# An attention kernel's masks through DRAM, the shift's stores first, and weights, tokens and halo rows in small pieces

**Profiler page.** The page is one execution under the profiler, slowest core; times in us unless marked ns, Lnnn a source line. Parts: engine busy times, 40 slices in busy tenths (PEclk is TensorE's granted clock), DMA queues, the critical chain, the costliest instruction groups (busy, mean ns, idle before and its releaser), DMA issues. The chain is left out here.

```text
span 628.7 us, 12275 instructions; the slowest of 8 cores (617.2 to 628.7 us)
## 1 busy us (share of the span) xinstructions
PE 555.5 (88%) x4579; PEld 218.2 (35%) x4579; DVE 490.3 (78%) x835; ACT 402.0 (64%) x779; POOL 164.6 (26%) x224
## 2 busy tenths in 40 slices
PE   1877868899999889999999999999948899899993
PEld 0523541122223222322223232233214456466652
DVE  3488779989899887999899999994137886886555
ACT  1443110079888876999899999997867588342222
POOL 8233007201220120122012220111023676422221
PEclk9999885579999997999999999999989899999998
DMA  8422920223357484454433554420031000000000
GB/s 218 124 81 84 135 45 15 48 40 62 55 90 163 95 180 84 75 98 86 80 65 57 85 89 74 70 44 10 6 109 61 1 2 1 0 2 35 0 1 33
DMA packets 31872, 40.90 MB, mean 65 GB/s; under 512 B 8707, under 2 KB 22405, under 8 KB 31686
## 3 DMA queue, kind: packets, MB, share of 16 engines
q1 hardware_dynamic: 31174, 39.50, 30.9%
q10 hardware_dynamic: 640, 0.64, 0.5%
HBM read 31.05 MB, written 4.59 MB: 57 GB/s over the span
## 5 line engine op out<-in xcount | busy, mean ns | idle before, releaser
L888 DVE TENSOR_REDUCE mx<-s 128x1 f32<-128x1024 f32 x256 | 297.3, 1218 | 22.9 <-PE s L1010 21.1
L866 ACT ACTIVATE pt<-s 128x512 f32<-128x512 f32 x512 | 272.4, 600 | 42.0 <-PE s L1026 39.1
L1010 PE MATMUL s<-ka,qa 64*128 64x512 f16 x512 | 170.8, 411 | 6.6 <-DVE mx L888 3.3
L1026 PE MATMUL s<-qa,ka 64*128 64x512 f16 x512 | 162.7, 389 | 9.4 <-issue 7.7
L1052 PE MATMUL acc<-pt,v 128*32 128x256 f32 x2048 | 165.7, 396 | 0.8
L1026 PEld LDWEIGHTS s<-qa,ka 64*128 64x128 f16 x512 | 36.2, 93 | 116.1 <-ACT pt L866 81.2
L1052 PEld LDWEIGHTS acc<-pt,v 128*32 128x32 f32 x2048 | 41.1, 108 | 102.0 <-ACT pt L866 61.8
L795 POOL TENSOR_TENSOR mb<-mfull,down 128x8 f16<-128x8 f32 x16 | 3.2, 202 | 219.5 <-DVE mfull L892 219.5
L1345 ACT ACTIVATE sg<-gu 128x512 f32<-128x512 f32 x32 | 19.1, 597 | 60.2 <-PE gu L1628 59.0
L1282 POOL TENSOR_TENSOR h_lo<-hh,h_hi 128x512 f16<-128x512 f32 x32 | 37.1, 1160 | 71.4 <-ACT h_hi L1333 71.4
L1501 DVE TENSOR_TENSOR hh<-sg,gu 128x512 f32<-128x512 f32 x32 | 21.9, 686 | 37.3 <-issue 32.8
(11 more groups left out here) (268 smaller groups left out, 607.6 us busy)
## 6 DMA issues: line engine op xcount, KB each, us to landing
qa<-s_q SPq DMA_DIRECT2D x96, 128.0 KB, 3.9
ka<-s_k SPq DMA_DIRECT2D x96, 64.0 KB, 4.1
qa<-em SPq DMA_DIRECT2D x254, 16.0 KB, 1.8
gu_w<-in_xt SPq DMA_DIRECT2D x4, 512.0 KB, 8.9
s_k<-parts SPq DMA_DIRECT2D x8, 256.0 KB, 2.3
gu_w<-in_gate SPq DMA_DIRECT2D x1, 1920.0 KB, 13.2
gu_w<-in_up SPq DMA_DIRECT2D x1, 1920.0 KB, 13.1
down_w<-in_down SPq DMA_DIRECT2D x1, 1920.0 KB, 8.7
```

The source lines that it names most:

```text
L866: nc.scalar.activation(pt[:, tile % PTS], s2[:, entry % RINGS], ACT.Exp, scale=1.0 / SCORE_UNIT).then_inc(s2_free, 1)
L888: nc.vector.reduce_max(mx[:, h % TINY, tq, half:half + 1], s1[:, entry % 2].rearrange("p a k -> p (a k)"), AX_X).then_inc(s1_free, 1)
L1010: mm = nc.tensor.matmul(s1[:, entry % 2, w % 2], qa[0:ROWS, h % 2, kc, tq * P:(tq + 1) * P], ka[0:ROWS, h % 2, kc * CHUNK:(kc + 1) * CHUNK ...
L1026: nc.tensor.matmul(s2[:, entry % RINGS], ka[ROWS:P, h % 2, k * P:(k + 1) * P], qa[ROWS:P, h % 2, k // 4, c * CHUNK:(c + 1) * CHUNK], start ...
```

**Starting point.**

| | before |
|---|---|
| times of the runs, us | 661.63, 667.62, 626.11 (median 661.63) |
| profiled execution, us | 630.54 |
| its span (slowest core), us | 628.7 |
| mean granted TensorE clock of that core | 0.942 |
| busy: PE, VectorE, ScalarE, GpSimd | 88%, 78%, 64%, 26% |
| mean busy share of the 16 DMA engines, 92 to 466 us | about 0.4 |
| qa<-s_q, ka<-s_k: 128 and 64 KB each, issue to landing | 3.9 and 4.1 us (median) |
| qa<-em: 254 of 16 KB each, issue to landing | 1.8 us (median) |
| gu_w<-in_gate, gu_w<-in_up: 1920 KB each, issue to landing | 13.2 and 13.1 us |

**Reference program.**

```python
# X [4, 2048, 256]; 16 heads of 16; blocks of 32 tokens, n = 64 blocks
low     = mean_blocks(Q) @ mean_blocks(K).T * 0.25        # [64, 64] a head
row_max = low.max(-1);  norm = low - row_max + band * 5000
hi_mask = norm >= top_k(norm, 256).min()                  # the 256 best blocks of a head
# chosen blocks: exact attention with the maximum over the chosen blocks of a row
attn    = exp(Q K^T * 0.25 - max_vals);  hi_out = attn @ V;  hi_norm = attn.sum()
# the others: the block's mean score stands for all 32 x 32
low_attn = exp(low - row_max - 10000 * hi_mask) * 32;  low_out = low_attn @ mean_blocks(V)
out = (hi_out * hi_corr + low_out * low_corr) / (hi_norm * hi_corr + low_norm * low_corr + 1e-6)

x = layernorm(X + out)
# 15 experts (top 2 of 16 by router, the 16th is the identity) and a shared one with a causal conv of 3 taps
x = layernorm(x + routed(x) + shared(x))
```

**Modification.** A head's masks leave the tile `em` in one store to a new DRAM tensor `wide` (128 KB) and come back in two loads of 64 KB (before: eight transfers of 16 KB from `em` straight to `qa`). Head 0 keeps the old way. In SyncE's program the eight stores of the shift stand ahead of the loads for the head after the next one (before: behind `load_max` and four of the masks). The first pass waits for a head's masks once, at its first product (before: at each half). The halo's rows are issued at the end of heads 0, 1 and 2 (before: 1 and 2), the gate and up weights in 30 pieces of 128 KB at the end of heads 1 to 15 (before: two loads of 1920 KB at heads 3 and 4), the tokens in 8 pieces of 128 KB at heads 4 to 11 (before: two of 512 KB at heads 5 and 6).

```diff
...
@@ -648,7 +648,8 @@
         v_biased = sem("values_biased")
         low_arg_ready, low_used = (sem(n) for n in ("low_arg_ready", "low_used"))
         shift_in = [[sem(f"shift_in{k}_{kc}") for kc in range(KCH)] for k in range(2)]
-        subtracted = sem("subtracted")
+        subtracted, wide_stored = sem("subtracted"), sem("wide_stored")
+        mask_in = [sem(f"mask_in{k}") for k in range(2)]
         s1_ready, s1_free = sem("s1_ready"), sem("s1_free")
         low_copied, full_max, rounded, unrounded, mb_ready = (
             sem(n) for n in ("low_copied", "full_max", "rounded", "unrounded", "mb_ready"))
@@ -660,7 +661,6 @@
         os_ready, den_done, rec_done, att_done = (sem(n) for n in ("os_ready", "den_done", "rec_done", "att_done"))
         MAX_IN = 16 * 6
-        MASKS_IN = 16 * KCH
         EXP_IN = 16 * 6
         SHIFT_IN = 16 * QCH
@@ -728,6 +728,15 @@
                     sp.wait_ge(s2_free, S2["tile", (h - 1) * TILES - 1] + 1)
                     load_operands(sp, scr, qa, ka, h, ROWS, exp_in[h % 2])
+                def store_masks(h):
+                    sp.dma_start(scr["wide"][h].rearrange("c k r t -> (c k r) t"), em[:, h % EMS]).then_inc(wide_stored, 16)
+
+                def load_masks_of(h):
+                    sp.wait_ge(wide_stored, 16 * h)
+                    for c in range(QCH):
+                        sp.dma_start(qa[2 * HD:3 * HD, h % 2, :, c * CHUNK:(c + 1) * CHUNK],
+                                     scr["wide"][h, c].rearrange("k r t -> r k t")).then_inc(mask_in[h % 2], 16)
+
                 def store_shift(h):
                     sp.wait_ge(subtracted, h + 1)
                     for kc in range(KCH):
@@ -736,44 +745,56 @@
                             sp.dma_start(qa[ROWS + 2 * HD:ROWS + 3 * HD, h % 2, kc, c * CHUNK:(c + 1) * CHUNK],
                                          em2[at:at + HD, h % 2]).then_inc(shift_in[h % 2][kc], 16)
-                def halo_rows():
-
-                    sp.wait_ge(out_stored, 16 * 3)
+                def halo_mask_rows(c):
+
                     per = NBLK // KCH
+                    if c == 0:
+                        sp.wait_ge(out_stored, 16 * 3)
                     for i in range(HALO):
-                        for c in range(KCH):
-                            at = c * HROWS + i * HEADS
-                            sp.dma_start(hmask[at:at + HEADS], scr["mask"][:, HALO_B, c * per:(c + 1) * per]).then_inc(rows_in, 16)
-
-                def halo_sums_in():
+                        at = c * HROWS + i * HEADS
+                        sp.dma_start(hmask[at:at + HEADS], scr["mask"][:, HALO_B, c * per:(c + 1) * per]).then_inc(rows_in, 16)
+
+                def halo_low_rows():
                     for i in range(HALO):
                         own_rows = slice(i * HEADS, (i + 1) * HEADS)
                         sp.dma_start(hlow[own_rows], scr["lowm"][:, HALO_B]).then_inc(rows_in, 16)
+
+                def halo_maxima_and_x():
                     sp.dma_start(hrow[:], scr["rm"].rearrange("(o n) b -> o n b", o=1)).then_inc(rows_in, 16)
                     sp.dma_start(xh[:], t["xh"]).then_inc(rows_in, 16)
-                load_masks(sp, qa, em, 0, 1, range(KCH), mask_at[0][1])
-                sp.wait_ge(expanded, 2)
-                for c in range(QCH):
-                    load_masks(sp, qa, em, 1, c, range(KCH), mask_at[1][c])
+                load_masks(sp, qa, em, 0, 1, range(KCH), mask_at[1])
+                for h in (1, 2):
+                    sp.wait_ge(expanded, h + 1)
+                    store_masks(h)
+                    if h == 1:
+                        load_masks_of(1)
                 for h in range(HEADS):
+                    store_shift(h)
                     if h + 2 < HEADS:
                         load_max(h + 2)
-                        sp.wait_ge(expanded, h + 3)
-                        load_masks(sp, qa, em, h + 2, 0, range(KCH), mask_at[h % 2][0])
-                    store_shift(h)
-                    if h + 2 < HEADS:
-                        load_masks(sp, qa, em, h + 2, 1, range(KCH), mask_at[h % 2][1])
+                        load_masks_of(h + 2)
                     if 1 <= h < HEADS - 1:
                         load_exp(h + 1)
-
+                    if h + 3 < HEADS:
+                        sp.wait_ge(expanded, h + 4)
+                        store_masks(h + 3)
+
+                    if h == 0:
+                        halo_mask_rows(0)
+                        halo_mask_rows(1)
                     if h == 1:
-                        halo_rows()
+                        halo_mask_rows(2)
+                        halo_low_rows()
                     if h == 2:
-                        halo_sums_in()
-                    if 3 <= h < 3 + len(early):
-                        dst, src, done = early[h - 3]
-                        sp.dma_start(dst, src).then_inc(done, 16)
+                        halo_mask_rows(3)
+                        halo_maxima_and_x()
+                    if h >= 1:
+                        sp.dma_start(gu_w[:, h - 1, 0], t["gate"][:, h - 1]).then_inc(w_in, 16)
+                        sp.dma_start(gu_w[:, h - 1, 1], t["up"][:, h - 1]).then_inc(w_in, 16)
+                    if 4 <= h < 4 + OWN_T // P:
+                        c, j = divmod(h - 4, CHUNK // P)
+                        sp.dma_start(xin[:, c, j], t["x"][ds((h - 4) * P, P)]).then_inc(x_in, 16)
             @block.gpsimd
             def _(pool):
@@ -1003,8 +1024,10 @@
                     entry = S1["pair", w // 2]
                     if u == 0:
                         pe.wait_ge(max_in[h % 2], (h // 2 + 1) * MAX_IN)
-                    if u % (TILES // QCH) == 0:
-                        pe.wait_ge(mask_at[h % 2][u // (TILES // QCH)], (h // 2 + 1) * MASKS_IN)
+                    if h == 0 and u % (TILES // QCH) == 0:
+                        pe.wait_ge(mask_at[u // (TILES // QCH)], 16 * KCH)
+                    if h and u == 0:
+                        pe.wait_ge(mask_in[h % 2], 16 * QCH * ((h + 1) // 2))
                     if w % 2 == 0:
                         wait_s1(entry)
                     mm = nc.tensor.matmul(s1[:, entry % 2, w % 2], qa[0:ROWS, h % 2, kc, tq * P:(tq + 1) * P],
@@ -1310,7 +1333,7 @@
                 def split_gu(i):
                     if i == 0:
-                        act.wait_ge(w_in, 16 * 2)
+                        act.wait_ge(w_in, 16 * 2 * EXPERTS)
                     if i == EXPERTS:
                         act.wait_ge(shared_in, 16 * 3)
                     w = gu_part(gu_w, i, sh_w)
@@ -1397,7 +1420,7 @@
                 def front_a(ch, s, base):
-                    dve.wait_ge(x_in, 16 * QCH)
+                    dve.wait_ge(x_in, 16 * (OWN_T // P))
                     a = att[:, :, ch * TJ:(ch + 1) * TJ].rearrange("p h j d -> p j h d")
                     nc.vector.tensor_tensor(x1[:, s].rearrange("p j (h d) -> p j h d", h=HEADS),
                                             xin[:, s].rearrange("p j (h d) -> p j h d", h=HEADS), a, ALU.add).then_inc(seq, 1)
@@ -1704,6 +1727,7 @@
         "lowm": dram("s_lowm", [HEADS, NBLK, NBLK]),
         "mask": dram("s_mask", [HEADS, NBLK, NBLK], F16),
         "rm": dram("s_rm", [HEADS, NBLK]),
+        "wide": dram("s_wide", [HEADS, QCH, KCH, HD, CHUNK], F16),
     }
@@ -1758,13 +1782,11 @@
                 "xq": xin[:].rearrange("p c j d -> p (c j d)").rearrange("p (k a t) -> p k a t", k=QCH, a=HALVES),
                 "out_stored": kept_sem("out_stored"), "expanded": kept_sem("expanded"),
                 "max_in": [kept_sem(f"max_in{k}") for k in range(2)],
-                "mask_at": [[kept_sem(f"mask_at{k}_{c}") for c in range(QCH)] for k in range(2)],
+                "mask_at": [kept_sem(f"mask_at{c}") for c in range(QCH)],
                 "exp_in": [kept_sem(f"exp_in{k}") for k in range(2)],
             }
             prepare(nc, t, scr, keep)
-            tokens = [t["x"][ds(ch * CHUNK, CHUNK)].rearrange("(j p) d -> p j d", p=P) for ch in range(QCH)]
-            attend(nc, t, scr, keep, att, ((gu_w[:, :, 0], t["gate"], w_in), (gu_w[:, :, 1], t["up"], w_in),
-                                           (xin[:, 0], tokens[0], x_in), (xin[:, 1], tokens[1], x_in)))
+            attend(nc, t, scr, keep, att, gu_w, w_in, xin, x_in)
         ffn(nc, t, att, xh, hmv, hflag, identity, out, gu_w, w_in, xin, x_in)
```

More of the change, by code:

```diff
@@ L202, in _ @@
                 sp.wait_ge(expanded, 1)
-                load_masks(sp, qa, em, 0, 0, range(0, KCH // 2), mask_at[0][0])
+                load_masks(sp, qa, em, 0, 0, range(0, KCH // 2), mask_at[0])
                 sp.wait_ge(block_rows_in, 16 * 4)
@@ L321, in _ @@
                 act.wait_ge(expanded, 1)
-                load_masks(act, qa, em, 0, 0, range(KCH // 2, KCH), mask_at[0][0])
+                load_masks(act, qa, em, 0, 0, range(KCH // 2, KCH), mask_at[0])
                 act.wait_ge(scores_copied, 1)
@@ L582, in _, with attend @@
```

(2 more changed lines are left out.)

**Estimate beforehand.** It took TensorE as the limit in undisturbed stretches (21.89 of 22 us busy), VectorE close behind. Gains of 6 and 4 us less 2.5 us made about 8 us off about 628: 620 us, range 606 to 654.

**Outcome.** The edit saved 0.57% of the run time.

The changed kernel is faster by about half a per cent: 624.22 us (median) against 628.1 us, each over 20 runs, ratio 0.9943 (95% interval 0.9932 to 0.9954), so 3.6 us. The profiled execution took 623.72 us (before 630.54 us), span 621.9 us.

What follows compares the result with a forecast made beforehand.

Steps and rivals of the forecast that it cites:

- transfers cost time only where one lands late: SyncE's transfers, seen from 202 to 246 us: 88 matmuls missing, about 8 us, of which 6 us counted as removable.
- 8 us off: Whole kernel: 6 + 4 - 2.5, about 8 us off about 628 us, giving 620 us.
- the price of the halo's rows: Halo's last rows, issued about 2.5 us later; VectorE already waited 0.3 us for them, so 2.5 us lost once.
- The gains: Two gains: 6 us from weights in 128 KB pieces and 4 us from the shift.
- the forecast's terms (7.5 us): The sum 6 + 4 - 2.5: weights in pieces, the shift, less the halo's later rows.
- The gain at heads 5 and 6: Stretch from 202 to 246 us: 128 KB weight pieces replacing two 1920 KB loads remove 6 us.
- The gain of the late shift: First and disturbed heads, where ScalarE waits 39.1 us in all for scores: 4 us gained.
- the strongest risk: Masks needed at a head's first product land 2 us late in 14 heads: 28 us less gains, 648 us; slower 0.17.
- forecast 9.1: SyncE's issue time after the shift is ready: 4.7 us for eight stores, 3.2 for six loads, 1.2 for two mask loads.

**Why the prediction was wrong.**

The main cause of the measured outcome: the changed kernel removed stalls of 8 us and made one of about 5 us. The stalls removed are those of a late shift, the mask rows that each head's second pass reads. The one made is VectorE's wait for the rows of the halo (the two tokens ahead of a core's own) at head 4. Moving the last of these rows one head earlier, with the rest of the change in place, brought 0.9943 of the old time down to 0.9863 (618.8 us).

Point by point:

- That transfers cost time only where one lands late was right. The forecast said 8 us off; 3.6 us were measured.
- The step that failed is the price of the halo's rows, put at "2.5 us lost once". The wait itself came out near that: VectorE waited 2.9 us, before 0.3. It came in part by another way, since the last transfer went out only 1.1 us later (14.1 us after the first store of head 2's shift, before 13.0) and VectorE could start 4.5 us after its issue, before 3.0; why these rows landed more slowly was not shown, and with the weights whole it was 4.5 us too. But its cost was mis-sized: head 4 grew from 22.3 to 25.6 us in the median core and from 22.6 to 27.4 us in the slowest, and the kernel lost some 5 us by it, twice the forecast. In the slowest core TensorE stood 3.4 us, and its granted clock then was 0.50 from 182 to 186 us and 0.83 in the next 4 us, with 25 and 35 matmuls where the steady pace makes 43. The same sign stood in the trace before, where a stall of 3.6 us at 234 us was followed by a clock of 0.50 until 242 us, and the sum left it out for the halo.
- The gains were put at 10 us. In the heads they were 8: heads 1 to 3 went from 63.5 to 60.2 us, heads 5 and 6 from 46.1 to 41.3 us. With the halo's rows early the whole kernel gained 8.6 us. So of the 4 us between the forecast's terms (7.5 us) and the 3.6 us measured, some 2.5 are the halo's price and 1.4 the gains.
- The gain at heads 5 and 6 was ascribed to the weights in pieces, in place of two loads of 1920 KB. Pieces alone do cure these heads (41.7 us), but in the changed kernel they earn nothing. With the weights whole again and all else changed, the two heads took 41.3 to 42.0 us and the kernel 0.9951 of the old time against 0.9943, within each other's interval. Once the masks go over DRAM, SyncE issues the whole load 8.1 us and not 5.0 us ahead of the next head's loads, and it has landed when the shift comes. The Trainium skill (DMA: Bandwidth & Descriptors, Queues, rings and completion order) says that each DMA engine takes an issuer's descriptors in ring order; the trace before agrees, with the shift's stores issued at 229.9 us and the score that reads them at 237.0 us, behind engines that were over 0.9 busy until 234 us.
- The gain of the late shift was ascribed to its stores standing first. Where the masks go straight from the tile, that order does help: heads 1 to 3 take 60.3 us with it and the halo's new places, 64.5 us without either, the weights in pieces both times. In the changed kernel it earns nothing and costs the halo's delay. With the order of before and the rest changed, heads 1 to 3 took 60.5 us, no core waited for the halo's rows, and the kernel was faster, 0.9868. Two mask loads take SyncE 0.9 us where the four direct ones in front of the shift took 2.4, so SyncE is done before the shift is ready and the loads in front of it cost nothing. The forecast gave this effect of the masks' way over DRAM no term of its own.
- That the masks, needed at a head's first product and loaded last, would land late in 14 heads was named as the strongest risk. It did not come: in a steady head the last mask load was issued 9.4 us after the shift was ready (forecast 9.1), and steady heads take 19.8 us as before. Heads 7 to 15 together took 1.3 us more. With the shift behind the loads they took 178.8 us, as before, so the new order may have its part in that; these are single traces, and the cause stays open.

So of the four parts of the change (masks over DRAM, the order, the pieces, the halo's new places) the first carries the gain by itself. The kernel before with the masks over DRAM alone took 619.2 us in a single execution beside 626.0 and 627.7 us, with 60.3, 22.2 and 41.3 us for heads 1 to 3, 4, and 5 and 6. Putting the masks back to eight direct transfers, all else changed, took the gain away (0.9988), not because heads 1 to 3 or 5 and 6 grew again (60.3 and 41.3 us), but because the wait for the halo grew to between 4.7 and 6.4 us and head 4 to 29.0 us. Whether the new order alone would help the kernel before was not tried.

**What to carry to other kernels.**

Where one engine issues all transfers in order, count its issue time between two events that it waits for: fewer and larger transfers helped here by moving everything behind them forward. Putting the urgent transfer first is only worth it if the issuer would still be busy when the data is ready; otherwise it empties a gap and pushes the rest of the list back. Here, with the halo's new places, it was worth 4.2 us in heads 1 to 3 where the masks went straight from the tile, and nothing but a delay of the halo's rows once they went over DRAM. Follow each transfer that is moved back to its consumer, and price a stall of TensorE at its length plus the half-clock stretch that may come after it.

**What the runs showed that was not expected.**

A stall of 3.4 us lengthened the head by 4.8 us in the same core, with the granted clock at 0.50 after it; a stall of 1.2 us on another core left the clock at 1.00 and cost 1.8 us. Eight stores of 16 KB took SyncE from 4.9 to 6.4 us to issue: most take 0.59 us each, but in the slow groups looked at one of them takes 1.6 to 2.0 us. That is not a matter of busy DMA engines alone, as it also happened from 276 to 282 us of the kernel before, where they were at most 0.2 busy; the cause is open. And the remedies overlapped: heads 5 and 6 were cured by the pieces alone (41.7 us) and by the masks over DRAM alone (41.3 us), and heads 1 to 3 by the masks over DRAM alone (60.3 us) and by the new order and halo places with direct masks (60.3 us). So undoing one of several parts showed no loss in these heads, and only a part done alone told what it is worth.
